# Layer 2's products in row tiles of 32, and layer 0 unsplit in some chunks of a three-layer feature-crossing kernel

### What is the reference?

```python
for W in filters:                        # f0 (39*39, 128), f1 and f2 (128*39, 128)
    z = jnp.einsum('bfd,bgd->bfgd', x0, xk).reshape(b, f * g, d)
    cur = jnp.einsum('bpd,pm->bmd', z, W)
    outs.append(cur)
    xk = cur
result = jnp.concatenate(outs, axis=1)
return jnp.sum(result, axis=-1)          # the sum over d
...
h = jnp.concatenate([z, dense_ctx], axis=1)
h = jnp.maximum(h @ W_top1 + b_top1, 0.0)
h = jnp.maximum(h @ W_top2 + b_top2, 0.0)
y = h @ W_top3
```

### Which lines change?

Each product of 128 rows becomes four row tiles of 32 rows (2 samples x 16 dimensions), each with its own 80 columns of `blk` and its own bank of PSUM. `x2r` now holds the rows in the order (sample, dimension), brought there by a store to device memory and a load back. The 16 products of a group are issued in three bursts (6, 6 and 4 products, 64 matmuls in all) at slots 29, 69 and 109, into one bank of the layer-1 ring and the banks `a_ps`, `z_ps` and `post_ps`, which layer 0 leaves free there. The slots of layer 0 move closer together to leave them free. Layer 0 uses an unsplit float32 matmul for all chunks of quads 1 to 4 and for chunks 1, 3 and 5 of every later quad, so `z_hi` and `z_lo` fall away for them, and the product is written to `x_rot` in place. In the tail, VectorE shares the copies.

```diff
...
+ROWS = 32
+RT = P // ROWS
+PAIR = BLK // RT
+
+BURSTS = ((0, 6), (6, 12), (12, 16))
+
+PIECES = ((0, 4), (4, 8), (8, 12), (12, 15), (15, 16))
...
-A_AT = -14
-Z_AT = (-10, -4, 2, 8, 13, 18, 23)
+A_AT = -8
+Z_AT = (-6, -1, 4, 8, 12, 16, 20)
...
+WHOLE = (1, 3, 5)
...
-P2_SLOT = [29 + 4 * t for t in range(NBLK)]
-S2_SLOT, S2_PER_SLOT = 108, 1
-MLP1_SLOT = (153, 157, 161, 165)
+P2_SLOT = (29, 69, 109)
+S2_SLOT, S2_PER_SLOT = 114, 1
+MLP1_SLOT = (157, 160, 163, 166)
...
+PIECE_SLOT = (54, 94, 134, SLOTS + 3, SLOTS + 11)
...
+def is_whole(n, c):
+    return n <= QUADS or c in WHOLE
+
+
+def splits_before(n, c):
+
+    return sum(not is_whole(k, i) for k in range(n) for i in range(CHUNKS)) + sum(not is_whole(n, i) for i in range(c))
...
-        blk = sb("blk", [P, NBLK, BLK * FX])
+        blk = sb("blk", [P, NBLK, PAIR * FX])
...
+        ring = []
+        for abs_slot in range(GROUPS * SLOTS):
+            ring.append((abs_slot, None))
+            if abs_slot >= SLOTS and abs_slot % SLOTS in P2_SLOT:
+                ring.append((abs_slot, P2_SLOT.index(abs_slot % SLOTS)))
+        place = {user: k for k, user in enumerate(ring)}
+
+        def u_bank(j, s, w=None):
+            return u_ps[place[j * SLOTS + s, w] % RING]
+
+        def bank_is_free(pe, j, s, w=None):
+
+            k = place[j * SLOTS + s, w] - RING
+            if k < 0:
+                return
+            slot, pw = ring[k]
+            pj, (pi, pu) = slot // SLOTS, divmod(slot % SLOTS, BANKS)
+            if pw is not None:
+                pe.wait_ge(p2_copied, RT * (len(BURSTS) * (pj - 1) + pw) + 1)
+            elif pu in ACT_BANKS[pi % 2]:
+                pe.wait_ge(act_part, pj * NA + features_before(True, pi, pu + 1))
+            else:
+                pe.wait_ge(dve_part, pj * ND + features_before(False, pi, pu + 1))
+
+        def burst_banks(g, w, s):
+
+            if g < GROUPS - 1:
+                return u_bank(g + 1, s, w), a_ps, z_ps, post_ps
+            return (post_ps, a_ps, z_ps, x1_ps) if w % 2 else tuple(u_ps)
+
+        def burst_before(n, r):
+
+            j, w = divmod(n - 2, QUADS)
+            return RT * (len(BURSTS) * (j - 1) + w) + r + 1 if w < len(BURSTS) and j > 0 else 0
+
+        def copy_pairs(copy, w, r, bank):
+            t, end = BURSTS[w]
+            n = (end - t) * PAIR * FX
+            return copy(p2[:, :, BLK * t:BLK * end].rearrange("g f (t b) -> g t b f", b=BLK)[:, :, PAIR * r:PAIR * (r + 1), :],
+                        bank[:, 0:n].rearrange("g (t b f) -> g t b f", b=PAIR, f=FX))
...
-                    if j * SLOTS + s == max(in_xt, product + 1):
+                    if j * SLOTS + s == max(in_xt, product + (L0 if is_whole(n - 1, c) else 0) + 1):
...
-                    sp.wait_ge(z_ready, CHUNKS * (n - 1) + c + 1)
+                    sp.wait_ge(l0_done if is_whole(n - 1, c) else z_ready, CHUNKS * (n - 1) + c + 1)
...
+            def send_x2(g, k):
+
+                first, end = PIECES[k]
+                sp.wait_ge(x2_ready, g * TILES + end)
+                for arrived in x2r_in:
+                    reach(sp, arrived, 16 * (g - 1))
+                sp.dma_start(x2_rows[g % 2, :, first:end, :], x2[:, first:end, :]).then_inc(x2_out[k], 16)
+
+            def fetch_x2(g):
+                for k in range(len(PIECES)):
+                    sp.wait_ge(x2_out[k], 16 * (g + 1))
+
+                sp.wait_ge(l0_done, CHUNKS * (QUADS + 1))
+                rows = x2_rows[g % 2].rearrange("(t b) d m -> (b d) t m", b=BLK)
+                for w, (t, end) in enumerate(BURSTS):
+                    reach(sp, p2_ready, len(BURSTS) * (g - 1) + w + 1)
+                    sp.dma_start(x2r[:, t:end, :], rows[:, t:end, :]).then_inc(x2r_in[w], 16)
...
+                if is_whole(n, c):
+                    pe.wait_ge(z_ready, CHUNKS * n + c + 1)
+                    v = v_whole[0:rows, WHOLE.index(c), :] if n > QUADS else vs[0:rows, c, :]
+                    pe.matmul(x1_ps[:], v, x_rot[0:rows, c, :],
+                              start=(c == 0), stop=(c == CHUNKS - 1)).then_inc(l0_done, 1)
+                    return
...
-                    t = P2_SLOT.index(s)
-                    if t == 0:
-                        pe.wait_ge(x2r_in0[0], NBLK * 16 * (g + 1))
-                        pe.wait_ge(blk_in, BLK * 2 * 16 * (g + 1))
-                        pe.wait_ge(dt_copied, g + 1)
-                        pe.wait_ge(xt_copied, QUADS * min(g + 2, GROUPS))
-                    if t % (NBLK // NARR) == 0:
-                        pe.wait_ge(x2r_in1[t * NARR // NBLK], NBLK // NARR * 16 * (g + 1))
-                    if t >= len(banks):
-                        pe.wait_ge(p2_copied, NBLK * g + t + 1 - len(banks))
-                    pe.matmul(banks[t % len(banks)][:, 0:BLK * FX], x2r[:, t, :], blk[:, t, :],
-                              start=True, stop=True).then_inc(p2_ready, 1)
+                    w = P2_SLOT.index(s)
+                    pe.wait_ge(x2r_in[w], 16 * (g + 1))
+                    pe.wait_ge(blk_in, BLK * 16 * (g + 1))
+                    pe.wait_ge(dt_copied, g + 1)
+                    if g < GROUPS - 1:
+                        bank_is_free(pe, g + 1, s, w)
+                        reach(pe, z_lo_ready, splits_before(QUADS * (g + 1) + w + 2, 0))
+                        pe.wait_ge(z_ready, CHUNKS * (QUADS * (g + 1) + w + 2))
+                        pe.wait_ge(xt_copied, min(QUADS * (g + 2) + (0, 0, 2)[w], ALL_QUADS))
+                        reach(pe, p2_copied, RT * (len(BURSTS) * g + w))
+                    if g == GROUPS - 1 and w == 1:
+                        pe.wait_ge(s0_reduced, ALL_QUADS)
+                    if g == GROUPS - 1 and w > 1:
+                        pe.wait_ge(p2_copied, RT * len(BURSTS) * g + RT // 2 * (w - 1))
+                        pe.wait_ge(p2_copied_dve, RT // 2 * (w - 1))
+                    t, end = BURSTS[w]
+                    for k in range(end - t):
+                        for r, bank in enumerate(burst_banks(g, w, s)):
+                            rows = slice(ROWS * r, ROWS * (r + 1))
+                            last = pe.matmul(bank[:, PAIR * FX * k:PAIR * FX * (k + 1)], x2r[rows, t + k, :], blk[rows, t + k, :],
+                                             start=True, stop=True)
+                    last.then_inc(p2_ready, 1)
...
+                for w, slot in enumerate(P2_SLOT):
+                    for r, bank in enumerate(burst_banks(g, w, slot)):
+                        if s == slot + 1 + r and (g < GROUPS - 1 or r % 2 == 0):
+                            act.wait_ge(p2_ready, len(BURSTS) * g + w + 1)
+                            copy_pairs(lambda out, x: act.activation(out, x, ACT.Copy), w, r, bank).then_inc(p2_copied, 1)
...
+                    dve.tensor_tensor(x_rot[0:rows, c, :] if is_whole(n, c) else z_ps[0:rows, :],
+                                      a_ps[0:rows, :], x_rot[0:rows, c, :], ALU.mult).then_inc(z_ready, 1)
...
+            for w, slot in enumerate(P2_SLOT):
+                for r, bank in enumerate(burst_banks(GROUPS - 1, w, slot)):
+                    if r % 2:
+                        dve.wait_ge(p2_ready, len(BURSTS) * (GROUPS - 1) + w + 1)
+                        copy_pairs(dve.tensor_copy, w, r, bank).then_inc(p2_copied_dve, 1)
...
```

More of the change, by code:

```diff
@@ L30 @@
 NBLK = P // BLK
-NARR = 8
+ROWS = 32
[3 more added lines that the diff above has]
+PIECES = ((0, 4), (4, 8), (8, 12), (12, 15), (15, 16))
 XR_ACT, XR_DVE = (2, 4, 6), (0, 1, 3, 5)
@@ L35 @@
 ALL_QUADS = GROUPS * QUADS
-HALF = D // 2
 XW = RPC * F + 1
@@ L95 @@
 XP_SLOT = [82 + 4 * q for q in range(QUADS)]
-XP_T_SLOT = (93, 105, 149, SLOTS + 25)
+XP_T_SLOT = (93, 104, 154, SLOTS + 25)
 XT_AFTER = 2
-LAST_HALF_SLOT, Y_SLOT, DENSE_SLOT, HALF_SLOT, BLOCKS_SLOT = 11, 21, 22, 96, 112
+Y_SLOT, DENSE_SLOT, BLOCKS_SLOT = 21, 22, 114
+PIECE_SLOT = (54, 94, 134, SLOTS + 3, SLOTS + 11)
 GATHER_LAST, GATHER_FROM = 7, 10
@@ L127, in build @@
         v_lo = sb("v_lo", [RPC * F, CHUNKS, M], F32R)
+        v_whole = sb("v_whole", [RPC * F, len(WHOLE), M])
         w1_hi = sb("w1_hi", [M, F * M], F32R)
@@ L169, in build @@
         w0_twice = nc.dram_tensor("w0_twice", (2, F, 2 * F, M), FP32).ap()
+        x2_rows = nc.dram_tensor("x2_rows", (2, P, D, M), FP32).ap()
         x0_rows = nc.dram_tensor("x0_rows", (P, D, FX), FP32).ap()
@@ L190, in build @@
         rot_in = [sem(f"rot_in{c}") for c in range(CHUNKS)]
-        x2r_in0 = [sem("x2r_in0")]
-        x2r_in1 = [sem(f"x2r_in1_{n}") for n in range(NARR)]
+        x2_out = [sem(f"x2_out{k}") for k in range(len(PIECES))]
+        x2r_in = [sem(f"x2r_in{w}") for w in range(len(BURSTS))]
         y_out = sem("y_out")
@@ L224, in build @@
         p2_copied = sem("p2_copied")
+        p2_copied_dve = sem("p2_copied_dve")
         s2_ready = sem("s2_ready")
@@ L313, in add_up @@
             eng.wait_ge(add_step, done + len(steps))
[L314 to L318, removed]
+            for k, (first, end) in enumerate(PIECES):
```

(62 more changed lines are left out.)

### What does the profiler show before the change?

The page is one execution under the profiler, slowest core; times in us unless marked ns, Lnnn a source line. Parts: engine busy times, 40 slices in busy tenths (PEclk is TensorE's granted clock), DMA queues, the critical chain, the costliest instruction groups (busy, mean ns, idle before and its releaser), DMA issues.

```text
span 1339.4 us, 22686 instructions
## 1 busy us (share of the span) xinstructions
PE 1255.2 (94%) x5973; PEld 1017.8 (76%) x5973; DVE 1146.2 (86%) x3615; ACT 808.7 (60%) x2493; POOL 990.8 (74%) x978
## 2 busy tenths in 40 slices
PE   0399999999999999999999999999999999999998
PEld 0267777767888788787888778887887878888886
DVE  4299999988889988998889988898899988899970
ACT  3156666666566755666566765667556665666543
POOL 7788788877888688886887878786888855555640
PEclk9999999999999999999999999999999999999999
DMA  8331132203222132212312132221312123120201
GB/s 254 87 88 52 32 90 56 61 19 83 61 55 52 20 87 56 63 37 46 86 43 59 25 83 59 53 57 20 88 54 62 39 44 85 40 55 25 36 1 16
DMA packets 106443, 77.89 MB, mean 58 GB/s; under 512 B 52535, under 2 KB 79161, under 8 KB 106237
## 3 DMA queue, kind: packets, MB, share of 16 engines
q1 hardware_dynamic: 95066, 71.31, 21.1%
q0 software_dynamic: 9984, 2.58, 2.1%
q10 hardware_dynamic: 1264, 2.56, 0.6%
HBM read 15.84 MB, written 5.74 MB: 16 GB/s over the span
## 4 chain that ended last, share of the span: by engine, by line
PE 75%; DVE 8%; POOL 8%; ACT 5%; issue 4%; DMA 0%; ACTq 0%; DVEq 0%; POOLq 0%
PE u_ps L525 50%; PE x_ps L500 9%; PE post_ps L553 5%; DVE parts L838 5%; PE post_ps L545 4%; POOL xg L420 4%; POOL parts L311 3%; PE post_ps L563 2%; ACT parts L728 2%; DVE z_ps L760 1%; PE post_ps L571 1%; DVE z_lo L751 1%; ACT xp L634 1%; PE post_ps L468 1%; PE u_ps L545 1%
## 5 line engine op out<-in xcount | busy, mean ns | idle before, releaser
L838 DVE SCALAR_TENSOR_TENSOR parts<-u_ps,xp,parts 128x128 f32<-128x128 f32 x2816 | 777.9, 343 | 66.8 <-PE u_ps L525 58.0
L728 ACT ACTIVATE parts<-u_ps,xp 128x128 f32<-128x128 f32 x1920 | 552.9, 373 | 385.8 <-PE u_ps L525 376.8
L311 POOL TENSOR_TENSOR parts<-parts 128x1024 f32<-128x1024 f32 x508 | 621.7, 1224 | 206.4 <-DVE parts L838 91.7
L525 PE MATMUL u_ps<-w_hi,x_hi 128*128 128x512 f32 (+1 forms) x1280 | 558.0, 436 | 9.1 <-DVE parts L838 5.5
L525 PE MATMUL u_ps<-w_hi,x_lo 128*128 128x512 f32 (+1 forms) x1280 | 496.1, 388 | 0.0
L525 PE MATMUL u_ps<-w_lo,x_hi 128*128 128x512 f32 (+1 forms) x1280 | 495.1, 387 | 0.0
L420 POOL DMA_INDIRECT xg<-tbl,ids_all x312 | 297.2, 952 | 90.5 <-issue 67.2
L525 PEld LDWEIGHTS u_ps<-w_hi,x_hi 128*128 128x128 f32 x1280 | 241.6, 189 | 76.2 <-DVE parts L838 27.3
L525 PEld LDWEIGHTS u_ps<-w_hi,x_lo 128*128 128x128 f32 x1280 | 240.2, 188 | 49.1
L525 PEld LDWEIGHTS u_ps<-w_lo,x_hi 128*128 128x128 f32 x1280 | 242.2, 189 | 39.6
L662 ACT ACTIVATE z_hi<-z_ps 117x512 fp32r<-117x512 f32 (+1 forms) x217 | 131.5, 606 | 65.9 <-DVE z_ps L760 61.8
(11 more groups left out here) (70 smaller groups left out, 586.9 us busy)
## 6 DMA issues: line engine op xcount, KB each, us to landing
x_rot<-xt SPq DMA_DIRECT2D x620, 78.0 KB
x2r<-x SPq DMA_DIRECT2D x256, 32.0 KB
xg<-tbl,ids_all POOLq DMA_INDIRECT x312
w_twice<-L_rec_f SPq DMA_DIRECT2D x4, 760.5 KB
x_rows<-xp SPq DMA_DIRECT2D x8, 320.0 KB, 3.9
blk<-x_rows SPq DMA_DIRECT2D x128, 20.0 KB
wt_sb<-W_top SPq DMA_DIRECT2D x1, 768.0 KB, 13.9
x<-w_twice SPq DMA_DIRECT2D x4, 136.5 KB
```

Source lines behind the costliest of these rows:

```text
L311: eng.tensor_tensor(s[:, to:to + count], s[:, to:to + count], s[:, of:of + count], ALU.add).then_inc(add_step, 1)
L525: last = pe.matmul(out, x1[:, q % 2, r * P:(r + 1) * P], w[:, cols], start=(k == 0), stop=(k == 2))
L728: act.activation(parts[:, i % 2, features_of(True, i, u) + k, :], u_ps[s % RING][:, k * M:(k + 1) * M], ACT.Copy, scale=xp[:, j % 2, i, f: ...
L838: dve.scalar_tensor_tensor(acc, prod, x0, acc, ALU.mult, ALU.add).then_inc(dve_part, 1)
```

### How fast was the old version?

| what | before |
|---|---|
| time, median of 3 runs | 1340.4 us (1339.94 to 1340.47) |
| the profiled execution's own time, its span | 1341.19 us, 1339.4 us |
| granted TensorE clock, mean | 0.999 of full |
| TensorE matmul busy | 1255.2 us (94%) |
| VectorE busy | 1146.2 us (86%) |
| ScalarE busy | 808.7 us (60%) |
| layer 0 `z_hi` on ScalarE, 217 times | 606 ns mean |
| layer 0 `z_lo` on VectorE, 217 times | 681 ns mean |
| layer 0 `z_ps` on VectorE, 217 times | 689 ns mean |
| copy of a layer-2 product on ScalarE, 116 records of `post_ps` | 449 ns mean |

### What happened to the run time?

Run time went up by 3.5%.

The changed kernel takes 1386.15 us (median of 4 runs, 1383.27 to 1391.19) against 1340.25 us before (4 runs, 1339.94 to 1340.47). The ratio is 1.0347, with a 95% interval of 1.0316 to 1.0377: slower by 46 us.

What follows compares the result with a forecast made beforehand. TensorE was taken to bound the kernel from the second group on. Net 1.6 us saved per group, times seven 11 us, and 5 in the first group: 1340.4 - 11 - 5 = about 1324 us, range 1305 to 1339.

Steps and rivals of the forecast that it cites:

- changes by what TensorE gains or loses: Groups after the first, about 155 us each: only TensorE's work sets the change; net 1.6 us saved per group.
- 1 us of relief by the other engines: Per group, less ScalarE and VectorE work from unsplit chunks gives back about 1 us of TensorE's small pauses.
- The burst: Row tiles replacing 16 products a group: 6 us instead of 9.8, streams overlapping, loads mostly not; 3.8 us saved a group.
- The unsplit chunk: Layer 0: one float32 matmul of 0.98 us replaces three of 0.233; 0.28 dearer each, 3.2 us a group.
- The first group: Group where VectorE is fuller: VectorE loses about 19 us of work, TensorE gains 8; 5 us taken off.
- the tail: End of the kernel: two memory transfers in a row traded for fewer copies; no change.
- The strongest way to a slower kernel: Row tiles take turns at 0.115 us a load: plus 4.9 instead of minus 3.8 per group, 1385 us; slower given 0.14.

### Why was the prediction wrong?

The forecast was 1324 us, a gain; the change made the kernel 46 us slower, 1386.15 us.

**The main cause.** TensorE stops for ScalarE at places where it did not before. A group takes 163.4 us instead of 156.4, though by the work in it TensorE should gain 2.0, so about 9 us of new waits stand there. With nothing changed but the slots of the later steps (layer 2's weight, a transpose, the small network), moved two to six slots on, the kernel took 1351.87 us instead of 1386.15. (A slot is the making of one bank of layer 1, about 1 us.) With nothing changed but the order in which the copies walk that empty the bursts' banks, it took 1368.05 us, and with both 1338.05 us, level with the 1340 of before. TensorE's waits between 400 and 1200 us were 9.3 us before, 45.7 after and 11.2 with both. The new matmuls are in that last kernel too, and so are the unsplit chunks, the denser slots of layer 0 and the way of `x2r` through device memory: none of them costs 46 us by itself.

**The step that failed** is that a group "changes by what TensorE gains or loses": the forecast added up TensorE's work and 1 us of relief by the other engines, 1.6 us saved a group, and put new waits at nothing. The work came out no worse, 2.0 us saved; the waits came to about 9, of which the trace names 7.5. Before, TensorE waited at most 0.7 us at a time between 400 and 1200 us. The change packs ScalarE's work and its results' deadlines together: four copies of about 1.05 us due in four slots, layer 2's weight five slots behind the last burst, a transpose two slots behind the last of these matmuls, and the network three slots behind that. In the kernel before these gaps were 19, 3 and 4 slots. The transpose even stands in the same slot as ScalarE's copy of layer 2's sum, which must empty its bank first; before, it stood one slot later. TensorE then waited up to 1.8 us before the weight, 1.5 before the transpose and 1.1 before the network. An engine busy for 57% of the span said nothing of that. The forecast priced work by the share of busy time and left the deadlines out.

**The copies themselves became slower,** which the forecast didn't price either: 320 columns took ScalarE 449 ns before and 719 to 801 after, because the new copies walk the result in another order. With the old order kept they take 435 to 492 ns, and the kernel 18 us less.

**The burst was priced too high.** Six us a group were taken and 4.7 measured: four tiles start within 0.02 us of one another, and a step of four takes 0.11 us. The old products cost 8.7 rather than the 9.8 taken, so the saving was 4.0 where 3.8 were forecast. That these are so close is luck: two errors of over 1 us cancel. The Trainium skill (TensorEngine Tiling (Array Packing), Performance Considerations) warns that after such tiling the emptying of PSUM, which holds the banks, may become the bottleneck and tells to use ScalarE and VectorE for it. The trace agrees for the stalls behind the bursts: ScalarE alone copies, and TensorE waits 1.29 us there for a bank. For the 34 us of the later steps that page's rule is not the reason.

**The unsplit chunk was priced right in kind.** It costs TensorE 0.17 us more; 0.28 were forecast. Alone on the kernel before it took 1346.32 us, 6 us more: 1.1 us a group, so 0.9 of its 2.0 are given back by the relief of VectorE and ScalarE, where the forecast had taken about 1. Taken out of the changed kernel it gave nothing (1389.21 us).

**The first group** gained 2.4 us instead of 5, and the tail nothing, as forecast (39.4 us against 39.1), with a stretch at half clock in it that is told below.

**The strongest way to a slower kernel** had been given 1385 us, by row tiles that take turns. The time came out there, but its mechanism did not: the tiles run side by side. A right number was no proof of its reason.

**What stays open.** With both alterations a group still takes 156.9 us against 156.4 before, so the 2.0 us of saved work don't show. Some 1.6 us behind each of two bursts remain as a stall, and cutting the copies to 80 columns didn't move it (1338.89 us). In that kernel VectorE is without a pause after 2.25 us of idleness, and the trace names it in all waits. That the operations of layer 0 which fall there, moved by a few slots, would free it was not tried; nor were the denser slots of layer 0 taken back.

### What carries over to other kernels?

When work is gathered into bursts, price the slots behind the burst, not the averages: list what each engine must do there before the next bank is free, and compare it with the length of those slots. For a chain of fixed slots that passes through a second engine, leave in each gap the time of that engine's backlog; here two to six slots were worth 34 us. When a copy rearranges data, try the other order of its walk: here the one that writes neighbours together was quicker by 40%, worth 18 us.

### What did the runs show of the hardware?

- **The order of a copy.** ScalarE's copy of 128x480 floats took 1035 ns when consecutive elements were written 512 bytes apart, and 616 ns when pairs were written next to each other, with the reads from PSUM strided instead of contiguous. A copy of VectorE in the tail went from 1234 to 658 ns by the same alteration. Writing eight neighbours instead of two gave no clear gain: 128x320 took 449 ns so in the kernel before, and 435 to 492 ns with pairs. The Trainium skill (SBUF — State Buffer, Door 1: The DMA port swizzle) says that consecutive accesses within a 16-byte line run at full bandwidth, and that each step to a new line costs. The trace agrees in direction; it does not part the written side from the read side.
- **Row tiles in float32.** Four tiles of 32x80 take 0.11 us a step (each product passes in two such steps, as each matmul leaves two records), about the 0.115 us of a plain float32 matmul record with 128 columns in the tail before (8.97 us for 78). If the streamed columns alone set it, 80 columns would be a quarter of the 0.27 us that a record of 320 takes, 0.07. A possible reason is the load of 128 columns for each tile; this was not tried apart.
- **The clock in the tail.** In the changed kernel TensorE is busy for 3.05 of the 5 us from 1345 us on and for 3.33 of the next 5, while it waits for the last transfers and works through short bursts, and its granted clock then falls from 1.00 to 0.50, the lower of its two levels (1.2 of 2.4 GHz):

```profile
1350.00:1355.00 5.00, 3.33 (x79) 3.00 (x82) 1.19 (x2) 1.73 (x4) 0.00 (x0) 0.85 0.74 207
1355.00:1360.00 5.00, 3.36 (x60) 2.96 (x56) 4.70 (x6) 4.71 (x6) 0.00 (x0) 0.50 0.00 0
```

With both alterations the same happened in some runs and not in others: those with a mean clock of 0.995 or 0.996 took 1341.0 to 1341.1 us, the rest, at 0.999 and 1.000, 1337.0 to 1338.9. The profiles show it with one and the same tail. From the last layer-1 matmul on it took 38.9 us in the kernel with both alterations, where the clock was 0.66 and 0.50 in the 10 us from 1310 us on. It took 35.0 us in the one with copies cut short in groups 1 to 6, where the clock stayed at 1.00, though TensorE had been busy for the same 3.03 of 5 us before. So the tail is worth 4 us more when the clock stays up, and two kernels that differ by less than that should be compared at the same clock. The kernel before has a shorter dip there (0.94 and 0.72 in two windows of 5 us). In the changed kernel the fastest of the four runs took 1383.3 us at a mean clock of 0.996 and the slowest 1391.2 at 0.989, so part of its scatter goes with the clock too.
